# DLRM tower on one core: a tenth one-hot table in the first two groups, and the last layer's scores from one weighted sum

**Trace summary.** The page is one execution under the profiler, slowest core; times in us unless marked ns, Lnnn a source line. Parts: engine busy times, 40 slices in busy tenths (PEclk is TensorE's granted clock), DMA queues, the critical chain, the costliest instruction groups (busy, mean ns, idle before and its releaser), DMA issues.

```text
span 376.7 us, 7649 instructions
## 1 busy us (share of the span) xinstructions
PE 355.6 (94%) x3206; PEld 350.1 (93%) x3206; DVE 226.8 (60%) x199; ACT 154.6 (41%) x265; POOL 263.9 (70%) x285
## 2 busy tenths in 40 slices
PE   1987999996999999999999999999999999999997
PEld 0876999996999999999999999999999999999986
DVE  5999389623695339914695239924596238945321
ACT  3788653351423434334433524324433424336411
POOL 5777777777777777777777777777777777775210
PEclk9999999999999999999999999999999999999999
DMA  7995155314252243324242153324252142437110
GB/s 201 256 271 155 51 108 98 87 50 92 64 108 76 59 100 82 101 58 86 71 97 88 50 108 73 99 65 93 64 102 83 53 104 67 106 109 201 28 21 1
DMA packets 59450, 35.68 MB, mean 95 GB/s; under 512 B 47439, under 2 KB 52881, under 8 KB 59418
## 3 DMA queue, kind: packets, MB, share of 16 engines
q1 hardware_dynamic: 49427, 16.90, 20.1%
q0 software_dynamic: 9024, 17.98, 18.4%
q10 hardware_dynamic: 967, 0.33, 0.4%
HBM read 29.79 MB, written 5.20 MB: 93 GB/s over the span
## 4 chain that ended last, share of the span: by engine, by line
PE 75%; POOL 17%; issue 6%; DMA 1%; DVE 0%; ACT 0%; DVEq 0%
PE ps_g L422 27%; PE ps_g L472 19%; POOL emb L380 17%; PE ps_t L440 6%; PE ps_m L491 5%; PE ps_m L493 5%; PE ps_m L492 5%; PE ps_g L486 2%; PE ps_m L401 2%; PE ps_m L537 1%; PE ps_t L548 1%; PE ps_g L557 1%; PE ps_m L548 1%; DMA ids_all<-in_ids_dram 1%; DMA emb<-in_tbl_dram,ids_all 1%
## 5 line engine op out<-in xcount | busy, mean ns | idle before, releaser
L380 POOL DMA_INDIRECT emb<-in_tbl_dram,ids_all x272 | 259.4, 954 | 85.0 <-issue 80.4
L652 DVE TENSOR_TENSOR onehot<-ps_m,row_id 128x2048 fp32r<-128x2048 f32 x72 | 159.9, 2281 | 22.0 <-PE ps_m L401 22.0
L422 PE MATMUL ps_g<-onehot,table_high 125*128 125x256 f32 x576 | 142.5, 288 | 6.1 <-issue 2.8
L422 PE MATMUL ps_g<-onehot,table_low 125*128 125x256 f32 x576 | 138.3, 281 | 0.0
L422 PEld LDWEIGHTS ps_g<-onehot,table_high 125*128 125x128 f32 x576 | 110.0, 191 | 7.7 <-issue 6.7
L422 PEld LDWEIGHTS ps_g<-onehot,table_low 125*128 125x128 f32 x576 | 110.0, 191 | 0.0
L472 PE MATMUL ps_g<-featT 128*104 128x104 f32 x960 | 92.9, 255 | 0.7 <-ACT gram L836 0.4
L472 PEld LDWEIGHTS ps_g<-featT 128*104 128x104 f32 x960 | 91.0, 172 | 1.3 <-issue 0.7
L836 ACT ACTIVATE gram<-ps_g 104x832 f32<-104x832 f32 x60 | 51.7, 864 | 47.2 <-PE ps_g L472 44.4
L790 ACT ACTIVATE featT<-ps_g 128x512 f32<-128x512 f32 (+1 forms) x40 | 22.2, 555 | 66.5 <-PE ps_g L422 66.5
L663 DVE COPY featT<-ps_t 128x512 f32<-128x512 f32 (+1 forms) x35 | 21.1, 606 | 42.8 <-PE ps_t L440 42.8
(11 more groups left out here) (64 smaller groups left out, 287.7 us busy)
## 6 DMA issues: line engine op xcount, KB each, us to landing
gram_dram<-gram SPq DMA_DIRECT2D x60, 84.5 KB
emb<-in_tbl_dram,ids_all POOLq DMA_INDIRECT x272, 2.6
table_raw<-in_tbl_dram SPq DMA_DIRECT2D x9, 448.0 KB
w_raw<-in_W_top_dram SPq DMA_DIRECT2D x1, 1024.0 KB, 20.4
w_last<-in_W_top_dram SPq DMA_DIRECT2D x1, 1024.0 KB
x<-in_dense_t_dram SPq DMA_DIRECT2D x7, 128.0 KB
x<-gram_dram SPq DMA_DIRECT2D x7, 78.0 KB
w_raw<-in_W_top_dram SPq DMA_DIRECT2D x1, 512.0 KB, 21.6
```

Of the source, the lines that this page charges most:

```text
L380: pool.indirect_dma_start(out=emb[:, slot, k, :], out_offset=None, in_=tables[GATHERED_TABLES[f]][:, :], in_offset=bass.IndirectOffsetOnAx ...
L422: last = nc.tensor.matmul(onehot_rows(q, i, 1), part[:, i, r * DIM:(r + 1) * DIM], onehot[0:OH_PARTS, half % ONEHOT_BUFS, k, :], start=(r ...
L652: nc.vector.tensor_tensor(onehot[:, half % ONEHOT_BUFS, :, :], ps_m[i % 2][:, 0:GCOLS].unsqueeze(1).to_broadcast(shape), rows.unsqueeze(2) ...
```

**Timings so far.**

- median of 3 runs: 379.88 us (379.09 to 380.27)
- the profiled execution: 378.71 us, span 376.7 us, granted clock 1.00
- TensorE busy (PE): 355.6 us, 94%
- GpSimd busy (POOL): 263.9 us, 70%; 272 gathers of 954 ns, 80.4 us between them
- VectorE busy (DVE): 226.8 us, 60%; 72 one-hots of 2281 ns
- ScalarE busy (ACT): 154.6 us, 41%
- chain that ended last: PE 75%, POOL 17%, issue 6%

**Task.**

```python
# 26 embedding tables (1000, 1250, 12500 or 125000 rows of 128), 2048 samples
e = stack([tbl_f[ids[:, f]] for f in range(26)], axis=1)
combined = concatenate([dense[:, None, :], e], axis=1)             # 2048 x 27 x 128
z = einsum('bfd,bgd->bfg', combined, combined)[:, iu, ju]          # 351 pairs
h = concatenate([z, dense], axis=1)
h = maximum(h @ W_top1 + b_top1, 0)                                # 479 -> 512
h = maximum(h @ W_top2 + b_top2, 0)                                # 512 -> 256
y = h @ W_top3                                                     # 256 -> 1
```

**Patch.** Groups 0 and 1 use ten one-hot tables and 16 gathered ones, the other groups nine and 17 as before. One more table is loaded and split in group 0. h1_high and h1_low lie over the first of the three one-hot buffers, and a one-hot that is written there first in a group waits for the second layer that reads h1. ScalarE multiplies the first block of h2 by its weights, VectorE multiplies the second and adds, and TensorE sums over the partitions with a column of ones: two products for each group in place of four. The last group keeps the form of before. In group 0 one call of 8 filler products replaces three calls with 22.

```diff
-N_ONEHOT = 9
+N_ONEHOT = 10
+ONEHOTS = [10, 10, 9, 9, 9, 9, 9, 9]
...
+BATCHES = [[min(PER_BANK, N_TABLES - x - i) for i in range(0, N_TABLES - x, PER_BANK)] for x in ONEHOTS]
...
+def first_table(q):
+
+    return N_ONEHOT - ONEHOTS[q]
...
-        h1_high = sb("h1_high", [128, M1, GCOLS], fp32r)
-        h1_low = sb("h1_low", [128, M1, GCOLS], fp32r)
         h2 = sb("h2", [128, M2, GCOLS])
+        h2_part = sb("h2_part", [128, GCOLS])
+        h2_sum = sb("h2_sum", [128, GCOLS])
+        ones = sb("ones", [128, 1])
...
-        onehot = sb("onehot", [128, ONEHOT_BUFS, HALF_ROWS, GCOLS], fp32r)
+
+        with ExitStack() as ctx3:
+            h1_high = ctx3.enter_context(nc.sbuf_tensor("h1_high", [128, M1, GCOLS], fp32r))
+            h1_low = ctx3.enter_context(nc.sbuf_tensor("h1_low", [128, M1, GCOLS], fp32r))
+        onehot = sb("onehot", [128, ONEHOT_BUFS, OH_ROWS, GCOLS], fp32r)
...
-            def layer3(u, scores):
-                pe.wait_ge(h2_copied, M2 * (u + 1))
-                if u == 0:
-                    pe.wait_ge(vectors_loaded, 32)
+            def layer3(u):
+
+                pe.wait_ge(h2_summed, u + 1)
                 for b in range(SLOTS):
-                    for kt in range(M2):
-                        last = nc.tensor.matmul(scores[:, b:b + 1], h2[:, kt, tile_cols(b)], w3_sb[:, kt:kt + 1],
-                                                start=(kt == 0), stop=(kt == M2 - 1))
-                return last
+                    last = nc.tensor.matmul(ps_y[:, b:b + 1], h2_sum[:, tile_cols(b)], ones[:, :], start=True, stop=True)
+                last.then_inc(y_made, 1)
...
-                    if 2 + m < T_BATCHES:
+                    if 2 + m < len(BATCHES[q]):
                         transpose_batch(q, 1, 2 + m)
-                        if q == 0:
-                            keep_busy((4, 12, 6)[m])
+                if q == 0:
+                    keep_busy(8)
...
+                if n % ONEHOT_BUFS == 0 and i < ONEHOT_BUFS and q > 1:
+
+                    dve.wait_ge(h2_made, M2 * (q - 1))
...
+            def sum_h2(u):
+
+                dve.wait_ge(h2_scaled, u + 1)
+                dve.wait_ge(y_made, u)
+                nc.vector.scalar_tensor_tensor(h2_sum[:, :], h2[:, 1, :], w3_sb[:, 1:2], h2_part[:, :],
+                                               op0=ALU.mult, op1=ALU.add).then_inc(h2_summed, 1)
...
-                make_halves(q + 1, 0, ONEHOT_BUFS)
+                make_onehot(q + 1, 0)
+                if q > 0:
+                    sum_h2(q - 1)
+                make_onehots(q + 1, 1, ONEHOT_BUFS)
...
             def relu2(u):
+
+                act.wait_ge(h2_summed, u)
                 for m in range(M2):
                     act.wait_ge(h2_made, M2 * u + m + 1)
                     nc.scalar.activation(h2[:, m, :], h_bank(m), ACT.Relu, bias=b2_sb[:, m:m + 1])\
                         .then_inc(h2_copied, 1)
+                act.wait_ge(h2_copied, M2 * (u + 1))
+                nc.scalar.activation(h2_part[:, :], h2[:, 0, :], ACT.Copy, scale=w3_sb[:, 0:1]).then_inc(h2_scaled, 1)
```

More of the change, by code:

```diff
@@ L21 @@
 LAST = GROUPS - 1
-N_ONEHOT = 9
+N_ONEHOT = 10
+ONEHOTS = [10, 10, 9, 9, 9, 9, 9, 9]
 SMALL = min(TABLE_ROWS)
 ONEHOT_TABLES = [f for f in range(N_TABLES) if TABLE_ROWS[f] == SMALL][:N_ONEHOT]
-GATHERED_TABLES = [f for f in range(N_TABLES) if f not in ONEHOT_TABLES]
+TABLE_ORDER = [f for f in range(N_TABLES) if f not in ONEHOT_TABLES] + ONEHOT_TABLES
+N_RESIDENT = min(ONEHOTS)
+GATHERED_TABLES = TABLE_ORDER[:N_TABLES - N_RESIDENT]
 N_GATHERED = len(GATHERED_TABLES)
-TABLE_ORDER = GATHERED_TABLES + ONEHOT_TABLES
-SPLIT = N_GATHERED + 1
+SPLIT = 1 + N_TABLES - N_ONEHOT
 OH_ROWS = 8
 OH_PARTS = SMALL // OH_ROWS
-OH_HALVES = 1
-HALF_ROWS = OH_ROWS // OH_HALVES
-HALVES = N_ONEHOT * OH_HALVES
 ONEHOT_BUFS = 3
@@ L42 @@
 PER_BANK = 512 // TILE
-BATCH_SIZES = [min(PER_BANK, N_GATHERED - i) for i in range(0, N_GATHERED, PER_BANK)]
-T_BATCHES = len(BATCH_SIZES)
+BATCHES = [[min(PER_BANK, N_TABLES - x - i) for i in range(0, N_TABLES - x, PER_BANK)] for x in ONEHOTS]
+BATCH_SIZES = [size for q in range(GROUPS) for b in range(SLOTS) for size in BATCHES[q]]
 EMB_SLOTS = 8
@@ L58 @@
 PER_GRAM = CHUNK * 128 // GCOLS
-COPIES = -(-N_ONEHOT // 2)
+ONEHOTS_AT = [sum(ONEHOTS[:q]) for q in range(GROUPS + 1)]
+COPIES_AT = [sum(-(-x // 2) for x in ONEHOTS[:q]) for q in range(GROUPS + 1)]
+BATCHES_AT = [SLOTS * sum(len(sizes) for sizes in BATCHES[:q]) for q in range(GROUPS + 1)]
 BLOCK = 3
@@ L84, in pair_row, with batch_at, batches_after @@
     return i * (2 * FEATURES - i - 1) // 2 + j - i - 1
+def first_table(q):
+    return N_ONEHOT - ONEHOTS[q]
+def batch_at(q, b, i=0):
+    return BATCHES_AT[q] + b * len(BATCHES[q]) + i
 def batch_slot(n):
     slot = n % EMB_SLOTS
-    return slot, sum(BATCH_SIZES[k % T_BATCHES] for k in range(slot, n + 1, EMB_SLOTS))
+    return slot, sum(BATCH_SIZES[k] for k in range(slot, n + 1, EMB_SLOTS))
 def bank_uses(bank, n):
     return len(range(bank, n, 2))
-def batches_after(i):
-    return [k for k in range(T_BATCHES) if max(0, N_ONEHOT - 1 - T_BATCHES + k) == i]
+def batches_after(q, i):
+    n = len(BATCHES[q])
+    return [k for k in range(n) if max(0, ONEHOTS[q] - 1 - n + k) == i]
 def build(nc, dense_t, ids, ids_t, tables, w1, w2, b2, w3, scratch, out):
@@ L212, in build @@
         h2_copied = sem("h2_copied")
+        h2_scaled = sem("h2_scaled")
+        h2_summed = sem("h2_summed")
         y_made = sem("y_made")
@@ L240, in transposed_batch @@
         def transposed_batch(q, b, i):
-            n = (SLOTS * q + b) * T_BATCHES + i
-            k = BATCH_SIZES[i]
+            n = batch_at(q, b, i)
+            k = BATCH_SIZES[n]
             src = ps_t[n % 2][:, 0:k * TILE]
@@ L337, in _ @@
                 pack_x1(q)
-            sp.wait_ge(onehot_used, HALVES * GROUPS)
+            sp.wait_ge(onehot_used, ONEHOTS_AT[GROUPS])
             sp.dma_start(w1_last[:, :, :], weights[0][0]).then_inc(last_weights_loaded, 16)
@@ L372, in _ @@
             for t in range(N_TILES):
-                for i in range(T_BATCHES):
-                    n = t * T_BATCHES + i
+                q, b = t // SLOTS, t % SLOTS
+                for i, size in enumerate(BATCHES[q]):
+                    n = batch_at(q, b, i)
                     slot, _ = batch_slot(n)
@@ L377, in _ @@
                         pool.wait_ge(transposed, n - EMB_SLOTS + 1)
-                    for k in range(BATCH_SIZES[i]):
+                    for k in range(size):
                         f = i * PER_BANK + k
@@ L398, in spread_ids @@
             def spread_ids(q, i):
-                row = i * GROUPS + q
+                row = (first_table(q) + i) * GROUPS + q
                 nc.tensor.matmul(ps_m[i % 2][:, 0:GCOLS], ident_r[:, row:row + 1].to_broadcast([128, 128]),
@@ L404, in onehot_product @@
             def onehot_product(q, i):
+                table = first_table(q) + i
+                n = ONEHOTS_AT[q] + i
                 if q == 0:
@@ L414, in onehot_product @@
                 elif i == 2 * PER_GRAM:
[L415 to L430, removed]
+                    pe.wait_ge(products_copied, COPIES_AT[q] + 1)
+                pe.wait_ge(onehot_made, n + 1)
+                for k in range(OH_ROWS):
+                    for part in (table_high, table_low):
+                        last = nc.tensor.matmul(
+                            onehot_rows(q, i, 1), part[:, table, k * DIM:(k + 1) * DIM],
+                            onehot[0:OH_PARTS, n % ONEHOT_BUFS, k, :],
+                            start=(k == 0 and part is table_high), stop=(k == OH_ROWS - 1 and part is table_low))
+                last.then_inc(onehot_used, 1)
+                if i + 3 < ONEHOTS[q]:
+                    pe.wait_ge(onehot_made, n + 2)
                     spread_ids(q, i + 3)
             def transpose_batch(q, b, i):
-                n = (SLOTS * q + b) * T_BATCHES + i
+                n = batch_at(q, b, i)
                 slot, count = batch_slot(n)
@@ L438, in transpose_batch @@
                     pe.wait_ge(bank_copied[n % 2], bank_uses(n % 2, n))
-                for k in range(BATCH_SIZES[i]):
+                for k in range(BATCH_SIZES[n]):
                     last = nc.tensor.transpose(ps_t[n % 2][:, k * TILE:(k + 1) * TILE], emb[:, slot, k, :], ident[:, :])
@@ L443, in products_and_transposes @@
             def products_and_transposes(q):
-                for i in range(N_ONEHOT):
+                for i in range(ONEHOTS[q]):
                     onehot_product(q, i)
-                    for k in batches_after(i):
+                    for k in batches_after(q, i):
                         transpose_batch(q, 0, k)
@@ L450, in features_ready @@
                 for bank in range(2):
-                    pe.wait_ge(bank_copied[bank], bank_uses(bank, (SLOTS * q + b + 1) * T_BATCHES))
+                    pe.wait_ge(bank_copied[bank], bank_uses(bank, batch_at(q, b + 1)))
                 if b == 0:
```

(80 more changed lines are left out.)

**Outcome.** The kernel now needs 0.52% more time.

The changed kernel takes 381.29 us (380.88 to 381.47, five runs) against 379.14 us of the kernel before (378.64 to 380.27, five runs of the same session): ratio 1.0052, 95% interval 1.0033 to 1.0072. It is slower by 2.15 us. The forecast was 379.4 us, with no change as the likeliest case.

What follows compares the result with a forecast made beforehand. The prediction took VectorE to set the pace in group 0, gathers to bind group 1 and TensorE the rest. Its terms, +1.9 - 2.4 = -0.5 us, gave 379.4 us, range 377.4 to 381.3.

Steps and rivals of the forecast that it cites:

- After the first two groups the kernel is bound by TensorE's own work: From group 2 on: TensorE's work runs back to back, one table's products starting 1.97 us before the next.
- Half of the third layer goes: Third layer, 4.9 us in six groups, 0.8 us each: half saved, 6 x 0.4 = 2.4 us, all on the chain.
- The tenth table costs 3.4 us in group 0 and 1.8 in group 1, less 3.3 us of waits: Groups 0 and 1: an added table's cost, less vanished TensorE waits for embeddings; group 2 starts 1.9 us later.
- Dropping 14 filler products gives nothing: Group 0: fewer fillers save no time, as that stretch waits for the copies and the store.
- ScalarE's extra pass and VectorE's sum stay just off the chain: Weighted sum on ScalarE and VectorE: should stay just off the chain, adding nothing to the forecast sum.
- the strongest rival of the forecast: ScalarE's extra pass delays gram copies, about 0.4 us in six groups, cancelling layer 3's gain: 381.8 us; slower overall had 0.22.
- The sum: Whole kernel: 1.9 us later start of group 2 against 2.4 us saved in layer 3, -0.5 us in all.

**Why the prediction was wrong.**

The main cause of the measured outcome is the place of TensorE's operands in SBUF, the core's on-chip memory. The change puts 2080 bytes ahead of the weights and the one-hot buffers, and 256-column products with the one-hots then take 118.3 ns from start to start instead of 115.7. With nothing but unused bytes added behind the ones, so that all of these operands stood at their old places modulo 4096 bytes, the changed kernel took 377.38 us instead of 381.29 us. Each measured against the kernel before in its own session, that is 1.56 us faster instead of 2.15 us slower, 3.7 us in all and more than the whole loss. The other way round, 32 unused bytes in the kernel before, with no instruction changed, made it 381.87 us against 379.21 us; of that loss 1.95 us stand in five groups at a granted clock of 1.00, and a part of the rest may come from the clock, which fell once there (0.80 at 90 to 95 us).

Point by point:

- **After the first two groups the kernel is bound by TensorE's own work.** Right, and it is why the outcome is what it is: the chain was 89% TensorE after, and each nanosecond per product counts. The step that failed is the unspoken one behind it, that the products themselves keep their rate. The forecast took 1.97 us for a table from the rows of before and carried it over to a new layout; after, it was 2.02 to 2.04 us.
- **Half of the third layer goes, 0.4 us in each of six groups, all on the chain.** The size was right: layer 3 held the chain 0.81 us per group before and 0.37 us after. The gain did not reach the end, because the slower products took 0.4 us per group: the period went from 42.79 us only to 42.70 us. With the old places restored it was 42.24 us, 0.1 us per group more than layer 3 accounts for, which stays unexplained.
- **The tenth table costs 3.4 us in group 0 and 1.8 in group 1, less 3.3 us of waits: +1.9 us.** Right in its mechanism, somewhat small: group 2 started 2.45 us later, and 2.1 us later with the old places (104.65 against 102.58 us). VectorE's step of 3.39 us per table and the vanished waits (3.27 us before, none after) showed as said. The terms that were left out: the first tables' arrival, 0.33 us later in this profile (6.69 instead of 6.36 us), and a wait of 0.34 us of the first gram product for the copy of the last pair of tables, which is now two tables wide. Without the tenth table, the rest unchanged, the kernel took 379.86 us.
- **Dropping 14 filler products gives nothing.** TensorE waits for ScalarE's gram copies behind the fillers (1.16 us after, 0.44 us before), which agrees with it; it was not run by itself.
- **ScalarE's extra pass and VectorE's sum stay just off the chain.** Right. The gram of a group's second tile takes 6.16 or 6.17 us from its first product to its last, before and after alike, so the strongest rival of the forecast, gram copies delayed by 0.4 us in each group, did not happen. That the time landed near this rival's 381.8 us was chance: it came there for another reason.
- **The sum.** +1.9 - 2.4 = -0.5 us was the account for a layout without effect. With the layout put right, the measured difference was 377.38 - 378.94 = -1.6 us (-1.0 us between the profiled executions); as made, it was +2.15 us. The range ended at 381.3 us, 0.01 us above the measured median, but the direction missed: the chances were 0.42 for no change, 0.36 for faster and 0.22 for slower, and the measured interval, 0.33 to 0.72% slower, lies in the last.

The Trainium skill, in TensorE: Matmul & The Clock Gate, "Back-to-back issue gap", gives 262 cycles for 256 columns on the warm clock as the gap of an isolated product, by an estimate 109 ns, and says that in a stream of weight loads and products both set the spacing. This case's products each come with a weight load and took longer, 115.5, 118.3 and 119.7 ns in the changed kernel at a granted clock of 1.00. Between these three only unused bytes ahead of the operands differ.

The Trainium skill, in TensorE: Matmul & The Clock Gate, "Step-by-step: what each phase is for", says that the moving operand and the weights are read through two independent ports. No run here looks into the ports; what the runs show is that moving the one-hots alone by 32 bytes (118.3 instead of 115.7 ns) slows the products that stream them, and moving w1 too takes the x products, whose streamed operand keeps its place, from 117.1 to 119.0 ns.

**What to carry to other kernels.**

When a change adds, removes or resizes a tensor in a kernel that TensorE bounds, compare the start-to-start time of unchanged products in the two traces before anything else, and print the byte where each operand starts. A layout-only control, the kernel before with a like shift as padding, costs one run and separates the placement from the change; here it was slower by 2.7 us, and 2016 more bytes behind the ones in the changed kernel turned a loss of 0.5% into a gain of 0.4%. A small tensor such as a column of ones can be allocated behind the large operands, or padded so that these keep their places modulo 4096 bytes. Rounding it up to a multiple of 64 bytes is not enough: that made it worse, 382.44 us.

**What the runs showed of the hardware.**

- Start-to-start time of 256-column products by the byte where the one-hots begin: 198016 gave 115.7 ns; 202112 (the same modulo 4096) 115.5; 200192 (a multiple of 128, another place modulo 4096) 117.9; 198048 and 200096 (odd multiples of 32) 118.3; 200128 (an odd multiple of 64) 119.7. For these, a start on 64 bytes was worse than one on 32.
- The x products follow the weights: with w1 at 172352, 176448 and 174528 they took 117.5, 117.1 and 116.8 ns, at 172384 and 174432 119.0 and 118.8, at 174464 120.0. The streamed x was moved only by multiples of 4096 bytes.
- The distance between the two operands orders both. It follows from the allocations: the start of the one-hots less that of the high tables, and the start of w1 less that of the high part of x, modulo 128. At 64 the one-hot products took 115.5 to 117.9 ns and the x products 116.8 to 117.5; at 96 they took 118.3 and 118.8 to 119.0; at 0 they took 119.7 and 120.0. This is an order in eight traces and no shown cause, as no run moved both operands together. The h products do not keep to it: at a distance of 64 they took 115.0 to 118.0 ns, and 116.7 and 117.9 at the same places modulo 4096 with ten tables and with nine.
- At the good places the tables still come at two rates, 1.83 and 1.89 us for 16 products, nearly always the same ones within a group. What sets the rate of a single table stays open; no run isolated it.
- TensorE's granted clock was 0.66 over 5 us behind 5 us in which TensorE was busy for 2.63 us, at the end of group 1 in the kernel before with 32 bytes ahead of the one-hots. The kernel before itself was busy for 2.33 us in the same stretch and its profile stays at 1.00, so such a stretch is not always followed by a fall. The tenth table takes the wait away: the changed kernel's profile shows 1.00 throughout, and none of its five executions had a mean clock below 0.998.
